# Two more units of sixteen scored from split parts, and another start for GpSimd's low queries

### What is the reference?

```python
kc = k_cache[block_table].reshape(bsz, L, HK, D)      # L = 512, HK = 8, D = 128
vc = v_cache[block_table].reshape(bsz, L, HK, D)
k_all = jnp.concatenate([kc, k], axis=1)
v_all = jnp.concatenate([vc, v], axis=1)
...
scores = jnp.einsum('bqhd,bkhd->bhqk', q, k_all) * SCALE
scores = jnp.where(valid[:, None, None, :], scores, -1e+30)
probs = jax.nn.softmax(scores, axis=-1)
o = jnp.einsum('bhqk,bkhd->bqhd', probs, v_all)
```

### Which lines change?

Units 0 and 9 of each pair are scored split; whole are now 6, 7 and 8. `q_lo` of a group waits, besides for its `q_hi`, until the scores of the unit two ahead of the group's first are done. In GpSimd's order the value gathers of a step now stand ahead of `q_lo`. (`group_heads`, unchanged, gives the split units of a group: `q_lo` now covers 4, 2, 3 and 4 units of the groups of a pair, before 3, 2, 2 and 4.)

```diff
-        WHOLE = (0, 6, 7, 8, 9)
+        WHOLE = (6, 7, 8)
...
                 pool.wait_ge(q_hi_made, group_count(tile, unit) + 1)
+
+                wait(pool, scores_done, unit_count(tile, unit) - 1)
                 nc.gpsimd.tensor_tensor(q_lo[:, slot, first:last, :], q_seq[par][:, h + first:h + last, :],
                                         q_hi[:, slot, first:last, :].bitcast(F32), ALU.subtract).then_inc(q_lo_made, 1)
 
-            pipeline(pool, TILES, UNITS, [(low_queries, HK - QUERIES_AHEAD), (load_values, HK // 2)])
+            pipeline(pool, TILES, UNITS, [(load_values, HK // 2), (low_queries, HK - QUERIES_AHEAD)])
```

### What does the profiler show before the change?

The page is one execution under the profiler, slowest core; times in us unless marked ns, Lnnn a source line. Parts: engine busy times, 40 slices in busy tenths (PEclk is TensorE's granted clock), DMA queues, the critical chain, the costliest instruction groups (busy, mean ns, idle before and its releaser), DMA issues. The chain is left out here.

```text
span 2058.7 us, 51070 instructions
## 1 busy us (share of the span) xinstructions
PE 2004.1 (97%) x15056; PEld 1816.5 (88%) x15056; DVE 1593.6 (77%) x4871; ACT 1580.7 (77%) x3838; POOL 769.9 (37%) x955
## 2 busy tenths in 40 slices
PE   7999999999998999999999999999999999998998
PEld 6888888888887999999999999999999999998997
DVE  2678787777767877878878878878878878875997
ACT  4378888888877887888887887888888878875564
POOL 0067666666663333333332333332332332330000
PEclk9999999999998999999999999999999999999999
DMA  6644434433367877877977878888878888781111
GB/s 188 186 137 127 121 113 127 124 113 103 103 184 236 279 266 251 296 267 250 296 264 257 290 260 268 279 263 276 271 264 283 265 261 292 255 284 50 42 52 47
DMA packets 344560, 426.60 MB, mean 207 GB/s; under 512 B 31953, under 2 KB 279633, under 8 KB 344466
## 3 DMA queue, kind: packets, MB, share of 16 engines
q1 hardware_dynamic: 307072, 292.95, 45.6%
q0 software_dynamic: 36288, 132.14, 19.0%
q10 hardware_dynamic: 1106, 0.38, 0.1%
HBM read 370.68 MB, written 54.67 MB: 207 GB/s over the span
## 5 line engine op out<-in xcount | busy, mean ns | idle before, releaser
L992 DVE CUSTOM_DVE_ANT_0 scored<-scores,mask_rows 128x544 f32<-128x544 f32 x512 | 368.0, 719 | 228.7 <-issue 215.9
L1191 PE MATMUL outs<-probs_t,v_seq 128*128 128x128 f32 x4096 | 541.2, 275 | 1.0 <-DMA v_seq<-in_v_cache,rows_now 1.0
L1191 PEld LDWEIGHTS outs<-probs_t,v_seq 128*128 128x128 f32 x4096 | 497.9, 192 | 1.3 <-issue 1.2
L954 POOL TENSOR_TENSOR q_lo<-q_seq,q_hi 128x256 fp32r<-128x256 f32 (+2 forms) x128 | 142.4, 1113 | 763.5 <-ACT q_hi L1079 763.5
L1057 ACT ACTIVATE probs<-scored,top 128x544 f32<-128x544 f32 x512 | 383.3, 749 | 15.0 <-DVE top L992 12.3
L1086 ACT ACTIVATE probs_t<-cached_t 128x512 f32<-128x512 f32 x512 | 301.5, 589 | 67.2 <-PE cached_t L1172 65.9
L1172 PE MATMUL cached_t<-ident,probs 128*128 128x128 f32 x2048 | 308.6, 273 | 0.1
L945 POOL DMA_INDIRECT v_seq<-in_v_cache,rows_now x252 | 251.6, 998 | 69.2 <-issue 69.2
L1011 DVE TENSOR_TENSOR k_lo<-k_seq,k_hi 128x544 fp32r<-128x544 f32 x352 | 265.6, 755 | 5.8 <-ACT k_hi L1068 5.8
L1068 ACT ACTIVATE k_hi<-k_seq 128x544 fp32r<-128x544 f32 x352 | 229.5, 652 | 51.2 <-PE scores L1158 51.2
L665 POOL TENSOR_TENSOR roped<-straight,crossed 128x512 f32<-128x512 f32 x160 | 206.3, 1289 | 161.6 <-DVE straight L601 121.4
(11 more groups left out here) (181 smaller groups left out, 3521.9 us busy)
## 6 DMA issues: line engine op xcount, KB each, us to landing
k_seq<-in_k_turned SPq DMA_DIRECT2D x1024, 128.0 KB, 4.2
q_kept<-x_in SPq DMA_DIRECT2D x128, 256.0 KB, 2.3
q_seq<-q_kept SPq DMA_DIRECT2D x64, 512.0 KB, 6.2
mask_rows<-mask_rows_kept SPq DMA_DIRECT2D x64, 272.0 KB, 7.0
v_seq<-in_w_turned SPq DMA_DIRECT2D x48, 256.0 KB, 3.7
v_kept<-x_in SPq DMA_DIRECT2D x128, 64.0 KB, 2.4
v_seq<-in_wo_turned SPq DMA_DIRECT2D x16, 512.0 KB, 4.1
k_kept<-x_in SPq DMA_DIRECT2D x32, 256.0 KB, 2.3
```

The costliest lines, as they stand in the source:

```text
L992: nc.vector.tensor_tensor_reduce(scored[:, unit % 2, :], scores[:, FIRST:LAST], mask[par][:, :], -SCALE, 3.0e38, ALU.add, ALU.min, top[:, ...
L1191: ins = nc.tensor.matmul(outs[:, i, quad * P:(quad + 1) * P], v_seq[par][:, c, h * D:(h + 1) * D], probs_t[:, unit % 2, c, :], start=(c == ...
```

### How fast was the old version?

| | before |
|---|---|
| time, median of 3 runs (lowest to highest) | 2057.89 us (2055.65 to 2059.12) |
| profiled execution: its own time / its span | 2060.57 us / 2058.7 us |
| busy: TensorE (PE) / VectorE (DVE) / ScalarE (ACT) / GpSimd (POOL) | 97% / 77% / 77% / 37% |
| TensorE busy from 1000 to 1400 us, in the attention | 394.23 of 400 us |
| TensorE's scores waiting for VectorE's mask, 1000 to 1700 us (18 pairs) | 8.1 us, 18 times |
| key page, median from issue to landing | 4.2 us |

### What was predicted before the run?

TensorE was taken to set the attention's pace, busy 394.23 of 400 us. From 2057.9 us, less 11.5 us (split units) and 7 us (waits), plus 4 us (late keys), came 2043.4 us; predicted 2043 us, range 2034 to 2059 us.

### Faster or slower?

Change in run time: +0.32%.

The changed kernel took 2064.52 us (median of 12 runs, 2059.75 to 2068.17), the kernel before 2057.97 us beside it (12 runs, 2055.65 to 2059.12): a ratio of 1.0032, 95% interval 1.0023 to 1.0042. It is slower by about 6.6 us, where 14.5 us of gain were forecast and the range ended at 2059 us. The profiled execution, 2060.16 us with a span of 2058.3 us, lies at the low end of its runs, and the profiled execution of the kernel before, 2060.57 us, above all of its twelve. So the two traces, whose spans differ by 0.4 us, show where the gain went; the 6.6 us by which the medians differ have no place in them.

What follows compares the result with a forecast made beforehand.

Steps and rivals of the forecast that it cites:

- A split unit is cheaper by 0.18 us: Attention, TensorE: a split unit takes 2.07 us against 2.25 us whole; two in each of 32 pairs save 11.5 us.
- With the new wait q_lo starts when scores end: GpSimd's q_lo runs beside the mask; only the rest of its 1.29 us beyond the mask still holds k_lo up.
- Half of the 14.4 us of waits comes back: TensorE's waits for masks delayed by k_lo beside q_lo, 0.45 us in each of 32 pairs; half counted on, 7 us.
- The keys for unit 0 come 0.7 us late: ScalarE's rounding of unit 0's keys waits 0.7 us in pairs without a projection, partly absorbed; 4 us charged.
- The terms were added: Whole kernel: the forecast was a plain sum, 2057.9 - 11.5 - 7 + 4 = 2043.4 us.
- The way to the other side: GpSimd's q_lo delays the mask 0.6 us four times in 32 pairs, 77 us: 2123 us; chance of slower 0.14.
- 13 split units in a row: VectorE has 13 split units in a row, with some 0.1 us to spare in each; no separate charge.

### Why was the prediction wrong?

The main cause of the measured loss is unit 0 of each pair, now scored split. Its `k_lo` is made between the masks of units 14 and 15 of the pair before, where two things come too late for it: GpSimd's `q_lo`, held back 0.7 to 1.4 us by four value gathers issued ahead of it, runs into it (1.73 or 2.42 us instead of 0.70 us); and in most second pairs of a tile (a tile is two pairs) the keys it needs have not landed (`k_hi`, the rounded keys that `k_lo` is made from, waited up to 2.6 us). TensorE then waits for the mask behind. With unit 0 alone made whole again the kernel took 2028.64 us instead of 2064.52 us; with unit 0 split, two gathers moved behind `q_lo` and the keys issued some 2 us earlier it took 2026.19 us. The distances from one unit's mask to the next give the balance of the changed kernel's trace against the one before, over 16 tiles: units 0, 1 and 9 are 10.3 us shorter, units 2, 3 and 10 to 13 22.4 us shorter, and units 14 and 15 31.8 us longer (the traced execution lies at the low end of its runs).

Point by point:

- **A split unit is cheaper by 0.18 us; two in each of 32 pairs save 11.5 us.** The price was right where nothing waits: unit 9's mask distance went from 2.25 to 2.08 us, and splitting unit 9 in addition to GpSimd's part took the time from 2032.87 to 2028.64 us, 4.2 us of a forecast 5.7 us. That a cheaper unit shows almost in full was wrong for unit 0: what it saves itself, the unit before it pays several times over.
- **With the new wait q_lo starts when scores end, together with the mask.** This is the first step that failed. `q_lo` is made for four groups of units in a pair; two of them do so, 0.04 us after the mask's start; the gathers make the other two late, which is harmless in front of unit 8, where no `k_lo` is made, and not in front of unit 0. The trace of before had the gathers after `q_lo`, some 5 us of GpSimd's time; the diff put them in front, and the prediction read only the wait, not what the new order does to the start.
- **Half of the 14.4 us of waits comes back, 7 us.** A term mis-sized the other way: GpSimd's wait and order alone took the kernel to 2032.87 us, a ratio of 0.9867, 27 us. The 14.4 us were worked out from the row of the matmuls' waits, 8.1 us in 18 pairs. The weight loads in front of the scores had a row of their own, 13.9 us in 27 waits, and 13.9 / 18 x 32 = 24.7 us is about what came back; that the two agree is one case, not a rule. The distances between masks say where it came from: 16.3 us at units 10 and 11, the place of the 18 waits, so all of them and not half; the rest at units 14 and 15 (4.4 us), 2 and 3 (3.8 us) and others that the forecast left out. The mechanism held: where `q_lo` starts with the mask, the mask keeps its 0.72 us and `k_lo` takes 1.03 us instead of 1.7 us and more.
- **The keys for unit 0 come 0.7 us late for ScalarE in half of the pairs, and partly absorbed: 4 us.** This is the second step that failed. The place and the half of the pairs were right; the size was not. `k_hi` waited 15.8 us in all, and with two gathers moved behind `q_lo` issuing the keys earlier was worth 2060.5 - 2026.19 = 34 us. The 0.7 us was worked out from when the keys were needed before. The change's own gain brings that nearer: the last load is issued 3.01 us ahead of the mask of unit 14 instead of 4.06 us, 1 us that stands nowhere in the sum. It also took the median landing of 4.2 us; in the changed kernel the median is 2.7 us, and yet in one such pair the last load was issued at 1164.99 us and `k_hi` started at 1170.04 us, 5.0 us on. And it isn't absorbed: `k_hi`, `k_lo`, the normalising and the mask stand one behind the other on two engines that work in order.
- **The terms were added.** They act on the same instruction, `k_lo` of unit 0, and a wait for keys hides a collision with `q_lo`. Alone the two remedies, two gathers behind `q_lo` and the keys earlier, saved 4.0 and 11.3 us, together 38.3 us.
- **The way to the other side, q_lo holding the mask itself up for 77 us,** did not happen: the mask takes 0.72 us beside `q_lo`. No row shows the two together, the prediction said; the trace of before does, in the first tile, where the masks at 638.77, 649.00 and 669.57 us stand wholly beside a `q_lo` and take 0.72 us. The kernel became slower in another way, the one that the prediction had charged with 4 us. That 13 split units in a row might be too much for VectorE is not borne out either: with both remedies the units of the row keep 2.0 to 2.2 us, apart from units 11 and 15, where the end of `q_lo` still reaches `k_lo`, 2.37 us, and unit 4, which took 3.38 us before as well.

What the two parts do: GpSimd's part gains 27 us with unit 0 whole and nearly nothing with unit 0 split (2065.14 us for the split alone, 2064.52 us for both). With the split alone `q_lo`, now of four units, holds up `new_probs`, a step of VectorE's normalising, in front of unit 14's mask instead (8.6 us), and the keys are late by less. Why `k_hi` waited 31.4 us in all instead of 15.8 us when the gathers were split was not tried: the last load was issued only 0.2 us nearer to the mask of unit 14. Nor is it known why `k_lo` takes 2.42 us where `q_lo` comes latest.

### What carries over to other kernels?

When a change moves an instruction in an engine's order, work out when it now starts from what stands in front of it, not from its semaphore alone. A change that makes some steps faster also brings forward what the later ones need: price a load's slack after the gain, not before it. Two costs on one instruction can't be read off by removing one of them: the other steps in, so try both together. And when a stall is to be priced, don't stop at the matmuls' row of waits: here it showed about half, 14.4 us of 27 us. The weight loads' row and the distances between masks were nearer (the two rows overlap in time and can't be added).

### What did the runs show of the hardware?

Which VectorE instruction GpSimd's `q_lo` holds up depends on the kind of instruction. `k_lo`, with both inputs in SBUF, ends 0.6 us after `q_lo` and the 32-element `new_probs` (1.26 us instead of 0.23 us) at its end, where `q_lo` is already well under way when they start; the mask, which reads its scores from PSUM, takes 0.72 us with or without `q_lo` beside it, in all traces. The Trainium skill, page "SBUF — State Buffer", section "SBUF: two separate sides", says that GpSimd and VectorE share one pair of ports as an exclusive lock, and that among VectorE's instructions those with two SBUF inputs or in a two-port mode need it, for the whole instruction. The trace agrees for `k_lo` (1.73 us beside a `q_lo` of 1.30 us) and for the mask.

By the same section whichever starts first has the pair. The trace of the kernel before agrees: 61 `k_lo` that start 0.31 to 0.42 us ahead of a `q_lo` keep their 0.70 us. Eight places in the changed kernel do not agree. At one unit 14 `k_lo` is recorded from 1246.54 us, 0.54 us before `q_lo` at 1247.08 us, and still ends 0.60 us after `q_lo`, as it does where `q_lo` came first. A gather was being issued in that half microsecond, but another gather beside a `k_lo`, at 1242.20 us, left it at 0.76 us. What held `k_lo` there is open.
